# A vision-tower kernel: two levels of patches transposed straight from their gather tiles, padding rows stored from another queue

## The chip, the cores and the metric

The kernel runs on one core of one Trainium2 chip. The metric is the device time of one execution in microseconds (us). The work is float32, apart from attention's split operands, which are bfloat16.

## The reference, cut to what matters

Sixteen images of 3 x 64 x 64 are cut into patches of 1, 2 and 4 pixels, put into the order of a Hilbert curve, grouped 16 to a token and projected. The levels with fewer tokens are stretched to 256 tokens by linear interpolation, the three are concatenated and fused. One attention layer and a mixture of 16 experts follow. The change touches the levels alone.

```
def _level(x, idx, W, b, p, gp):
    t = x.reshape(Bsz, C, h, p, h, p).transpose(0, 2, 4, 3, 5, 1).reshape(Bsz, h * h, p * p * C)
    t = t[:, idx]
    t = t.reshape(Bsz, h * h // gp, gp * p * p * C)
    return t @ W.T + b
outs = [_level(x, idx, W, b, p, GP) for idx, W, b, p in Ws]
outs = [outs[0]] + [_interp_linear(o, n_tokens) for o in outs[1:]]
y = jnp.concatenate(outs, axis=-1)
h = y @ Wf.T + bf
h = h + attention(layernorm(h))
h = h + experts(layernorm(h))      # top 2 of 16
```

## The kernel before, in words

Five instruction streams are written by hand, one per engine, and meet at semaphores; what stands in a stream is done in that order. There are three stages: a start, a loop over the 16 images with the steps of several images interleaved (`over_images`, steps from -3 on), and the experts. Only the start is changed.

**The start.** GpSimd (POOL) gathers the patches with 42 indirect DMAs into the memory `pixels`: two for level 2 (`g2`, 128 partitions x 768), eight for level 1 (`g1r`, 192 each), 32 for level 0 (`g0`, 48 each). Seven waits at six places (`at == 9` to `at == 29`) stand among the 32; they name results of other engines, though no gather reads or overwrites these. Behind the last gather POOL stores two tiles of padding rows (`padt`, `padt2`, 1.7 MB each) to `slot_rows`.

TensorE (PE) multiplies the levels' weights with their part of the fusing weight (`fold`), so that each level needs one product: `w2f`, `w1f`, `w0f`; ScalarE (ACT) and VectorE (DVE) copy these out of PSUM (`BK`, eight banks). Level 2 then goes from `g2` through DRAM (`g2_d`, L864 and L869) to come back with a token's patches in one row; PE transposes (`level2`, L892), ACT copies, PE multiplies (L938), DVE adds the bias (`o2s`, L1596). Level 1 goes the same way (`g1_d`, L871 and L873), is split over two halves of the partitions by DVE (`g1t`, L1587), transposed, copied and multiplied (`level1`, L947); four pairs of ACT copies (L1337) put the result into `hrow`. Level 2's result goes through DRAM too (`o2_d`, L875), back into `hrow` (L879, semaphore `ld_o2`).

**Into the loop.** ACT's first step (`f_xs`, L1404) waits for all 32 gathers (`ga0`) and stands behind the eight L1337 copies. PE waits for these copies (`act_o1`), `dve_wf` and `ld_o2`; then five unit products (`keep`, L958: a product with the identity, result unused), the transposes of the first image (`f_xT`, L892) and its interpolation (`f_h`, L968). ACT also stores the experts' biases: L1328 and L1329, of which the second writes 2048 rows from one DRAM tensor to another.

SyncE (SP) issues loads and the DRAM trips. Its later stores and loads of the loop are behind all of that on the same queue.

Of the kernel before, what the change touches and what calls it, by code (L numbers as in the profile page):

```python
# [15 lines left out]
def vit_tower(nc, x0, x1, x2, w0t, w1t, w2t, b012, wft, bf, idx0, idx1, idx2, w_qkv, w_out, b_out, ln_g, ln_b,  # L16
# [5 lines left out]
    P = 128  # L22
# [24 lines left out]
    NX1, NX2 = X1 // KH, X2 // P  # L47
    G1, B2 = GP // NX1, P // T2
    assert X0 + T2 + T1 == P
# [23 lines left out]
    g1_d = nc.dram_tensor("level1_patches", (idx1.shape[0], x1.shape[1]), fp32).ap()  # L73
    g2_d = nc.dram_tensor("level2_patches", (B, idx2.shape[0], C2), fp32).ap()
# [12 lines left out]
    with ctx:  # L87
# [22 lines left out]
        w2s = sb("w2s", [P, NX2, EM])  # L110
# [54 lines left out]
        g1 = carve(pixels, n_pixels)([T1, GP, B * C1])  # L165
# [14 lines left out]
        x2r = early([P, B // B2, X2])  # L180
        x2Ts = early([P, B // B2, NX2, P])
# [27 lines left out]
        g1t = under_qs([P, B // 2, X1])  # L209
        under_qs([P, B // 2, X1])  # L210
        padt2 = under_qs([P, PR, RW])
        x1Ts = under_qs([KH, B // 2, NX1, P])
        w2f = sb("w2f", [P, NX2, E])
# [101 lines left out]
        def hidden(t):  # L315

            if t < NEARLY:
# [8 lines left out]
                 "pe_wT act_wT pe_wf act_wf dve_wf dve_g1 dve_b pe_x2T_ act_x2T_ pe_o2 dve_o2 st_o2 ld_x2 ld_o2 pe_x1T_ act_x1T_ pe_o1 act_o1 st_g2 st_g1 ld_g1 st_qA0 st_qA1 st_qB0 st_qB1 ld_qk0 ld_qk1 ld_mx0 ld_mx1 pool_var1 pool_var2 pool_var3 pool_ln pool_h2 pool_r "  # L326
# [3 lines left out]
                 "out_done dve_lane st_bias m_b0 m_b1 m_b2 r_hot").split()  # L330
# [39 lines left out]

        def wait_prev(eng, which, count):

            if not (isinstance(count, int) and count <= 0):
                eng.wait_ge(which, count)


        def moe_loads(sp):
# [4 lines left out]
            def rows(t):  # L382
                at = sp.value_load(rowi[0:1, t:t + 1], min_val=0, max_val=NE * SEG + P * PR - P)
                if t == 0:
                    for p in range(2):
                        sp.wait_ge(s[f"st_id{p}"], 16 * TOPK * TT * ((SEEN + 1 - p) // 2) + 16)
                wait_prev(sp, s["m_xT"], t - NB + 1)
                sp.dma_start(xt[t % NB][:, :], slot_d[ds(at, P), :]).then_inc(s[f"m_x{t % NB}"], 16)
# [395 lines left out]
        def _(sp):  # L784
            sp.dma_start(i2[:, :], idx2.rearrange("(p c) -> p c", p=P)).then_inc(s["ld_idx2"], 16)
            sp.dma_start(i1[:, :], idx1.rearrange("(p c) -> p c", p=P)).then_inc(s["ld_idx1"], 16)
# [73 lines left out]
            by_image = g2_d.rearrange("b (p c) n -> c p b n", p=P)  # L860
            rows = g2_d.rearrange("(k b) (t g) n -> k (b t) (g n)", b=B2, g=GP)
            sp.wait_ge(s["ga2"], 16 * (T2 * GP // P))
            for c in range(T2 * GP // P):
                sp.dma_start(by_image[c], g2[:, c, :].rearrange("p (b n) -> p b n", n=C2)).then_inc(s["st_g2"], 16)  # L864
            for dst, src in behind_rows:
                sp.dma_start(dst, src).then_inc(s["ld_const"], 16)
            sp.wait_ge(s["st_g2"], 16 * (T2 * GP // P))
            for k in range(B // B2):
                sp.dma_start(x2r[:, k, :], rows[k]).then_inc(s["ld_x2"], 16)  # L869
            sp.wait_ge(s["ga1"], 16 * (T1 * GP // P))  # L870
            sp.dma_start(g1_d.rearrange("(p c) n -> p c n", p=P), g1r[:, :, :]).then_inc(s["st_g1"], 16)  # L871
            sp.wait_ge(s["st_g1"], 16)
            sp.dma_start(g1[:, :, :], g1_d.rearrange("(t g) n -> t g n", g=GP)).then_inc(s["ld_g1"], 16)  # L873
# [3 lines left out]
            sp.wait_ge(s["dve_g1"], 1)  # L877
# [10 lines left out]
        def _(pe):  # L888
# [5 lines left out]

            def fold():
                flat = BK[:, 0:2, :].rearrange("p b n -> p (b n)")
                for c in range(NX2):
# [6 lines left out]
                for c in range(NX2):  # L904
                    nc.tensor.matmul(BK[:, 2 + c // 2, c % 2 * E:(c % 2 + 1) * E], wT[:, c * P:(c + 1) * P], wf[:, 2, :],
                                     start=True, stop=True)
                for c in range(NX1):
                    at = X2 + c * KH
                    nc.tensor.matmul(BK[0:KH, 5, c * E:(c + 1) * E], wT[:, at:at + KH], wf[:, 1, :], start=True, stop=True)
                for p in range(2):  # L910
                    nc.tensor.matmul(BK[LV0[p], 6, 0:E], wT[:, X2 + X1:X2 + X1 + X0], wf[:, 0, :], start=True, stop=True)
                pe.wait_ge(s["dve_b"], 1)
                for l in range(3):
                    last = nc.tensor.matmul(BK[:, 6, E:2 * E], brep[:, l, :], wf[:, l, :], start=(l == 0), stop=(l == 2))
                for c in range(FC):
                    last = transpose(BK[:, 7, c * NE:(c + 1) * NE], b1r[:, c * P:(c + 1) * P], NE)
                last.then_inc(s["pe_wf"], 1)

            def level2():
                pe.wait_ge(s["ld_x2"], 16 * (B // B2))  # L920
                pe.wait_ge(s["act_wf"], 1)
                for k in range(B // B2):
                    for c in range(NX2):
                        at = k * NX2 + c
                        last = transpose(BK[:, at // 4, at % 4 * P:(at % 4 + 1) * P], x2r[:, k, c * P:(c + 1) * P], P)
                last.then_inc(s["pe_x2T_"], 1)
                pe.wait_ge(s["dve_wf"], 1)
                pe.wait_ge(s["dve_g1"], 1)
                for b in range(B // 2):
                    for c in range(NX1):  # L930
                        at = b * NX1 + c
                        last = transpose(BK[0:KH, 3 + at // 4, at % 4 * P:(at % 4 + 1) * P],
                                         g1t[:, b, c * KH:(c + 1) * KH], P)
                last.then_inc(s["pe_x1T_"], 1)
# [1212 lines left out]
```

## Time and profile before

| | us |
|---|---|
| runs, median of 3 (lowest, highest) | 773.23 (769.38, 773.40) |
| the profiled execution | 771.73 |
| its span, first to last instruction | 769.7 |
| first `f_xs` copy (L1404) starts | 67.85 |
| first `f_xT` transposes (L892) start, by the timeline (the chain, after the end of the products: 71.45) | 71.24 |

PE is busy 91% of the span, DVE 59%, ACT 48%, POOL 50%. The start is the part in which PE is not: in the page's forty slices of some 19 us its busy tenths read 3, 5, 5, 4, 7 and then 9 nearly throughout.

A row of a timeline has the start, the duration, the engine (SPq or ACTq: the engine's sequencer issuing a DMA), the line, the operation, what is written and read, and in brackets how long the engine was idle before it and what ended that. A float32 product appears as two records.

### The profile page before, as it was taken

Reading aid. Unit: us, or ns where it says so; the run is one execution under the profiler, and the core shown is the slowest. Engines: PE = TensorE matmul, PEld = TensorE weight load, DVE = VectorE, ACT = ScalarE, POOL = GpSimd, SP = SyncE. Lnnn points to the kernel's source line nnn. Section 1 sums busy time; section 2 is a strip of 40 time slices with the busy share of each in tenths; the row PEclk is TensorE's granted clock in tenths of the full one; section 3 lists DMA queues with packets and bytes.
Section 4 is the critical chain, followed back from the end, with each engine's and each line's share of the span. In section 5 each row is a group of like instructions: output and inputs, shape, how many; then the busy total and the mean of one; then the engine's idle time right before and its main releaser. Section 6 shows DMA issues by size and latency. Waiting matters only on the chain.

```text
span 769.7 us, 22571 instructions
## 1 busy us (share of the span) xinstructions
PE 697.1 (91%) x7799; PEld 604.2 (78%) x7799; DVE 453.2 (59%) x1321; ACT 367.7 (48%) x882; POOL 386.9 (50%) x599
## 2 busy tenths in 40 slices
PE   3554799999999999999889899999999999999996
PEld 3353676777777777777667888999999999998995
DVE  7400156788888888888886564444444444443448
ACT  1121236666666666666664333344334354343353
POOL 7573212457777777777675544333433433433322
PEclk9996979999999999999999999999999999999999
DMA  8686434444444444444419552847527543569569
GB/s 188 164 123 185 104 82 96 101 98 115 116 109 112 115 115 115 115 114 112 121 37 274 161 128 73 253 114 218 154 71 198 154 118 86 152 182 275 158 208 340
DMA packets 96842, 110.76 MB, mean 144 GB/s; under 512 B 18465, under 2 KB 85106, under 8 KB 96434
## 3 DMA queue, kind: packets, MB, share of 16 engines
q1 hardware_dynamic: 79250, 79.64, 40.7%
q0 software_dynamic: 11792, 27.18, 11.9%
q10 hardware_dynamic: 5712, 2.79, 2.2%
q8 instruction: 52, 0.85, 0.5%
q14 instruction: 36, 0.29, 0.1%
HBM read 142.22 MB, written 33.96 MB: 229 GB/s over the span
## 4 chain that ended last, share of the span: by engine, by line
PE 34%; issue 32%; POOL 10%; DVE 9%; SPq 3%; DMA 3%; POOLq 3%; another core or an unknown queue 2%; ACT 2%; DVEq 0%; ACTq 0%
PE BK L1038 5%; PE BK L986 5%; POOL pixels L774 5%; PE BK L1006 4%; PE BK L892 4%; PE BK L1027 4%; POOLq L773 3%; PE BK L994 2%; POOL pair_rows L764 2%; PE BK L1066 2%; PE BK L968 2%; PE BK L1083 2%; POOL slot_rows L1996 1%; DVE hr L758 1%
## 5 line engine op out<-in xcount | busy, mean ns | idle before, releaser
L544 ACT ACTIVATE pixels<-BK,shared 128x128 f32<-128x128 f32 x474 | 130.8, 375 | 197.6 <-PE BK L501 152.0
L501 PE MATMUL BK<-pixels,shared 64*128 64x128 f32 x2844 | 177.1, 275 | 4.2 <-issue 2.5
L501 PEld LDWEIGHTS BK<-pixels,shared 64*128 64x128 f32 x2844 | 171.3, 189 | 8.1 <-issue 7.7
L764 POOL DMA_INDIRECT pair_rows<-pixels x79 | 78.3, 992 | 197.4 <-DVE pixels L727 173.6
L520 PE MATMUL BK<-shared,pixels 64*128 64x192 f32 x1752 | 161.9, 330 | 2.5 <-DVE pixels L727 1.3
L520 PEld LDWEIGHTS BK<-shared,pixels 64*128 64x128 f32 x1752 | 143.8, 189 | 4.9 <-issue 4.7
L1643 DVE TENSOR_REDUCE negmax<-BK 128x6 f32<-128x1536 f32 x64 | 112.4, 1757 | 26.3 <-PE BK L1006 24.3
L1384 ACT ACTIVATE shared<-BK 128x1536 f32<-128x1536 f32 x64 | 92.7, 1448 | 7.4 <-PE BK L1027 6.3
L1996 POOL DMA_INDIRECT slot_rows<-xr,adr x64 | 64.7, 1011 | 37.7 <-issue 14.6
L713 DVE TENSOR_TENSOR pixels<-pixels 128x1 int32<-128x1 f32 x60 | 9.6, 160 | 106.3 <-PE BK L487 106.3
L1006 PE MATMUL BK<-shared 96*128 96x256 bf16 x384 | 54.7, 280 | 3.1 <-DMA shared<-qk_parts 2.0
L1027 PE MATMUL BK<-shared 99*128 99x256 bf16 x384 | 52.6, 273 | 1.1 <-ACT shared L1384 1.0
L1038 PE MATMUL BK<-shared,v 128*32 128x256 f32 x768 | 51.2, 385 | 1.0 <-ACT oT L1390 1.0
L1951 POOL TENSOR_TENSOR shared<-shared 128x512 bf16<-128x512 f32 (+1 forms) x32 | 29.3, 915 | 45.3 <-ACT shared L1365 44.9
L726 DVE TENSOR_TENSOR pixels<-BK,shared 128x192 f32<-128x192 f32 x73 | 26.1, 357 | 43.8 <-PE BK L520 41.7
L1006 PEld LDWEIGHTS BK<-shared 96*128 96x128 bf16 x384 | 35.2, 99 | 14.9 <-DVE negmax L1643 4.9
L1027 PEld LDWEIGHTS BK<-shared 99*128 99x128 bf16 x384 | 34.9, 97 | 12.2 <-ACT shared L1384 4.2
L1929 POOL DMA_INDIRECT pixels<-x,i x32 | 31.7, 991 | 16.1 <-issue 9.5
L774 POOL DMA_DIRECT2D pixels<-slot_rows x64 | 37.0, 578 | 4.2 <-issue 4.1
L1603 DVE BATCH_NORM_STATS2 st<-hr 128x6 f32 (+1 forms) x64 | 19.5, 347 | 31.2 <-ACT hr L1410 31.2
L1390 ACT ACTIVATE oT<-BK 128x256 f32<-128x256 f32 x48 | 18.3, 381 | 39.6 <-PE BK L1038 39.6
L1945 POOL TENSOR_TENSOR rs<-var,mhalf 128x2 f32<-128x2 f32 x48 | 34.0, 709 | 3.8
(245 smaller groups left out, 1097.2 us busy)
## 6 DMA issues: line engine op xcount, KB each, us to landing
shared<-ew SPq DMA_DIRECT2D x150, 288.0 KB
shared<-ew SPq DMA_DIRECT2D x75, 576.0 KB
shared<-qk_parts SPq DMA_DIRECT2D x112, 96.0 KB
shared<-expert_biases SPq DMA_DIRECT2D x75, 99.0 KB
pixels<-slot_rows POOLq DMA_DIRECT2D x64, 104.0 KB
qk_parts<-shared SPq DMA_DIRECT2D x32, 192.0 KB, 2.0
shared<-qk_parts SPq DMA_DIRECT2D x16, 288.0 KB
shared<-pair_rows SPq DMA_DIRECT2D x12, 384.0 KB, 8.6
```

Of the source, the lines that this page charges most:

```text
L501: last = nc.tensor.matmul(hidden(t)[h * HC + c], w1h[w][rows, (k + h) % NK, c * P:(c + 1) * P], xtT[p][rows, k, :], start=(c == 0 and k == ...
L520: last = nc.tensor.matmul(Y[h], hT[p][rows, c * P:(c + 1) * P], w2b[w][rows, c, :], start=(c == 0), stop=(c == FC - 1))
L544: last = nc.scalar.activation(hT[p][:, c * P:(c + 1) * P], hidden(t)[c], ACT.Gelu, bias=bias[w][:, c:c + 1])
L764: nc.gpsimd.indirect_dma_start(pair_d, bass.IndirectOffsetOnAxis(t_dst[:, t:t + 1], 0), ysum[t % NB][:, :], None).then_inc(s[f"m_sc{t % NB ...
L774: nc.gpsimd.dma_start(xt[t % NB][:, :], slot_d[ds(at, P), :]).then_inc(s[f"m_f{t % NB}"], 16)
L986: last = nc.tensor.matmul(dst[:, c % 2 * T:(c % 2 + 1) * T], wqkv[:, k, c * P:(c + 1) * P], x1T_[p][:, k, :], start=(k == 0), stop=(k == 1))
L1006: last = nc.tensor.matmul(S[:, a, t * T:(t + 1) * T], qs[p][0:KS, h, t * P:(t + 1) * P], ks[p][0:KS, h, :], start=True, stop=True)
L1027: last = nc.tensor.matmul(dst[:, a, t * T:(t + 1) * T], ks[p][:, h, t * P:(t + 1) * P], qs[p][:, h, :], start=True, stop=True)
L1038: last = nc.tensor.matmul(dst[32 * a:32 * a + 32, 0:T], v[p][:, t, GU * g + a, :], pT[:, GU * g + a, t * T:(t + 1) * T], start=(t == 0), s ...
L1384: nc.scalar.activation(pT[:, HU * u:HU * u + HU, :], src[:, :, :], ACT.Exp).then_inc(s["act_exp"], 1)
L1643: nc.vector.tensor_reduce(negmax[:, :, HU * u:HU * u + HU].rearrange("p t h -> p h t"), S[:, :, :].rearrange("p a (t k) -> p a t k", t=TT) ...
L1996: nc.gpsimd.indirect_dma_start(slot_d, bass.IndirectOffsetOnAxis(adr[p][:, k, t:t + 1], 0), xr[p][:, t, k, :], None).then_inc(s[f"st_id{p} ...
```

## The change

Level 2 and level 1 no longer go through DRAM on the way in. One ACT copy (`g2t`) and one DVE copy (`g1t`) put each image's patches side by side; PE transposes 128 x 96 pieces from these, eight times for each half. The index rows of level 1 are loaded by two DMAs, so that a token's halves lie on fitting partitions. `NX2` is now 8 pieces of 96 rows in place of 6 of 128. The copies out of PSUM are split: `pe_wf` is raised after the level-1 weights and again at the end, `x2Ts` and `x1Ts` are copied in two halves each. `b1T` moves from ACT to DVE, and ACT's bias stores go behind the level-1 copies. The output of level 2 has bank 0, level 1's banks 2 to 5, and level 1 no longer waits for `dve_o2`.

The padding is split: 15 of 16 parts of each tile are stored by SP ahead of the level-2 rows, the last part stays with POOL behind the gathers. POOL's waits are five, at 10, 13, 17, 22 and 27. PE does 22 unit products between `act_o1` and `ld_o2`.

```diff
             def level1():
-                pe.wait_ge(s["act_x1T_"], 1)
-                pe.wait_ge(s["dve_o2"], 1)
                 for b in range(B // 2):
+                    pe.wait_ge(s["act_x1T_"], b // 4 + 1)
...
                 pe.wait_ge(s["act_o1"], B // 4)
+                keep(22)
                 pe.wait_ge(s["dve_wf"], 2)
                 pe.wait_ge(s["ld_o2"], 32)
...
             def copies():
+                act.wait_ge(s["ga2"], 16 * (T2 * GP // P))
+                nc.scalar.activation(g2t[:, :, :].rearrange("p b (c n) -> p c b n", n=C2),
+                                     g2[:, :, :].rearrange("p c (b n) -> p c b n", n=C2), ACT.Copy).then_inc(s["act_g2"], 1)
                 act.wait_ge(s["pe_wT"], 1)
...
+            dve.wait_ge(s["ga1"], 16 * G1)
+            nc.vector.tensor_copy(g1t[:, :, :].rearrange("p b (g c) -> p g b c", c=C1),
+                                  g1r[:, :, :].rearrange("p g (b c) -> p g b c", c=C1)).then_inc(s["dve_g1"], 1)
             lanes()
...
                     at = c * GP + g
-                    if at == 9:
-                        pool.wait_ge(s["act_wf"], 2)
+                    if at == 10:
+                        pool.wait_ge(s["act_x2T_"], 1)
...
+                    if at == 27:
+                        pool.wait_ge(s["act_o1"], 4)
```

**SP, from the last interpolation loads to the loop's first stores.** Before: the level-2 patches stored, constants, patches loaded back, the same for level 1, then level 2's result.

```order
L813 DMA hl<-c_interp 64x256 x2
L864 DMA level_patches<-pixels 128x16x48 [waits ga2]
L864 DMA level_patches<-pixels 128x16x48
L866 DMA wqkv<-w_qkv 96x2x576
```
```order
L866 DMA lnb_b<-ln_b 128x192
L869 DMA shared<-level_patches 128x768 [waits st_g2]
L869 DMA shared<-level_patches 128x768
L871 DMA level_patches<-pixels 128x1536 [waits ga1]
L873 DMA pixels<-level_patches 64x3072 [waits st_g1]
L875 DMA level_rows<-shared 128x2x192 [waits dve_o2]
```

And now:

```order
L866 DMA lnb_b<-ln_b 128x192
L371 DMA slot_rows<-padt 15x8x3328 [waits dve_init]
L371 DMA slot_rows<-shared 120x3328
L873 DMA level_rows<-shared 128x2x192 [waits dve_o2]
L876 DMA pixels<-level_rows 16x8x192 [waits st_o2]
```

Six DMAs of the two trips are gone, the padding stands in their place, and the constants no longer queue behind `ga2`.

**POOL, the level-0 gathers** (`pixels<-x,i`; each row is one wait and the gathers up to the next). Before:

```order
L1929 DMA pixels<-x,i 128x48 [waits ld_idx0]
L1929 DMA pixels<-x,i 128x48 x8
L1929 DMA pixels<-x,i 128x48 [waits dve_wf,act_wf]
L1929 DMA pixels<-x,i 128x48 x2
L1929 DMA pixels<-x,i 128x48 [waits act_x2T_]
L1929 DMA pixels<-x,i 128x48 x4
L1929 DMA pixels<-x,i 128x48 [waits dve_g1]
```

The last six rows of the gathers now, with what follows them:

```order
L1936 DMA pixels<-x,i 128x48 [waits act_x1T_]
L1936 DMA pixels<-x,i 128x48 x4
L1936 DMA pixels<-x,i 128x48 [waits dve_o2]
L1936 DMA pixels<-x,i 128x48 x4
L1936 DMA pixels<-x,i 128x48 [waits act_o1]
L1936 DMA pixels<-x,i 128x48 x4
L371 DMA slot_rows<-padt 8x3328 [waits dve_init]
```

The wait for the folded weights ahead of the tenth gather is gone (the first is now for `act_x2T_`, ahead of the eleventh), and the last one, ahead of the final five, is for the level-1 copies in place of `ld_o2`.

**PE, from the folded weights to level 2's products**, now:

```order
L915 MATMUL BK<-wf,wT 96x192 x2
L889 MATMUL BK<-ident,shared 96x128 [waits act_g2]
L889 MATMUL BK<-ident,shared 96x128 x7
L919 MATMUL BK<-wf,wT 48x192 x2
L922 MATMUL BK<-wf,brep 128x192 [waits dve_b]
L922 MATMUL BK<-wf,brep 128x192 x2
L889 MATMUL BK<-ident,b1r 128x16 x6
L889 MATMUL BK<-ident,shared 96x128 [waits act_wf]
```

The first eight transposes of level 2 have moved in between the folded weights and the biases; all of level 2's stood behind `b1r` and a wait for `ld_x2` before.

## Rows read from the trace of the kernel before

**Rows 1.** Chain that ended last, 44 to 72 us: start, us, what.
```profile
49.46 6.09 another core or an unknown queue
...
56.55 10.27 another core or an unknown queue
...
67.88 3.56 PE BK L958 x10
71.45 0.37 PE BK L892 x2
```
**Rows 2.** Timeline of POOL, 0 to 75 us.
```profile
25.65 0.94 POOL L1929 DMA_INDIRECT pixels<-x,i  x1 [0.30 <-issue]
33.28 0.94 POOL L1929 DMA_INDIRECT pixels<-x,i  x1 [6.69 <-DVE w0f L1583]
34.53 1.71 POOL L1929 DMA_INDIRECT pixels<-x,i  x1 [0.31 <-issue]
...
62.29 0.94 POOL L1929 DMA_INDIRECT pixels<-x,i  x1 [0.30 <-issue]
```
**Rows 3.** Timeline of ACT, 0 to 75 us.
```profile
30.76 1.13 ACT L1318 ACTIVATE w2f<-BK 128x1152 f32<-128x1152 f32 x1 [16.10 <-remote]
...
35.24 1.45 ACT L1325 ACTIVATE shared<-BK 128x1536 f32<-128x1536 f32 x1 [2.83 <-PE BK L892]
...
35.75 0.98 ACTq L1329 DMA_DIRECT2D expert_biases<-eb  x1
...
66.85 0.98 ACT L1337 ACTIVATE pixels<-BK 64x384 f32<-64x384 f32 x2 [10.29 <-remote]
67.85 0.28 ACT L1404 ACTIVATE xs<-pixels 128x96 f32<-128x96 f32 x1
```
**Rows 4.** Timeline of PE, 0 to 75 us.
```profile
14.71 4.21 PE L905 MATMUL BK<-wf,wT 64*128 64x192 f32 x12 [1.09 <-issue]
...
20.13 0.88 PE L911 MATMUL BK<-wf,wT 64*48 64x192 f32 x4
...
23.15 0.82 PE L892 MATMUL BK<-ident,b1r 16*128 16x16 f32 x6
...
36.26 3.62 PE L892 MATMUL BK<-ident,shared 128*96 128x128 f32 x16 [1.05 <-DVE shared L1587]
39.67 4.66 PE L938 MATMUL BK<-w2f,shared 128*128 128x192 f32 x24
45.08 5.44 PE L947 MATMUL BK<-w1f,shared 96*128 96x192 f32 x32 [0.74 <-DVE shared L1596]
```
**Rows 5.** Timeline of DVE, 0 to 75 us.
```profile
19.44 1.62 DVE L1537 MEMSET xr<- 128x832 f32 x2
...
28.14 0.15 DVE L1570 TENSOR_SCALAR lane_i<-pid 128x1 int32<-128x1 f32 x1 [2.77 <-remote]
...
34.19 1.92 DVE L1587 COPY shared<-pixels 64x1536 f32<-64x1536 f32 x2 [1.69 <-DMA pixels<-level_patches]
36.21 1.93 DVE L1593 COPY pixels<-w0f 48x1536 f32<-48x1536 f32 x2
44.37 0.56 DVE L1596 TENSOR_TENSOR shared<-BK,hbias 128x384 f32<-128x384 f32 x1 [6.23 <-PE BK L938]
```
**Rows 6.** Timeline of SP's queue, 0 to 75 us.
```profile
54.17 0.80 SPq L879 DMA_DIRECT2D pixels<-level_rows  x2
```
**Rows 7.** DMA issues, 0 to 75 us: KB each, median us to landing.
```profile
i<-idx SPq DMA_DIRECT2D x1, 1.0 KB, 1.8
```
**Rows 8.** DMA queues, 41 to 48 us: packets, MB, share of 16 engines (the only queue).
```profile
q10 hardware_dynamic: 1245, 0.96, 109.7%
```
**Rows 9.** DMA queues, 64 to 78 us, the same columns.
```profile
q0 software_dynamic: 313, 3.42, 84.3%
```
**Rows 10.** Stretches: us, busy us (instructions) per engine, granted PE clock, DMA share, GB/s.
```profile
54.00:56.00 2.00, 0.00 (x0) 0.00 (x0) 0.00 (x0) 0.42 (x1) 1.43 (x2) 0.63 0.42 98
...
96.00:106.00 10.00, 9.38 (x34) 6.91 (x32) 6.04 (x6) 1.67 (x4) 1.51 (x5) 0.51 0.43 98
```

More of the change, by code:

```diff
@@ L369, in half, with padding @@
             return (i - p) // 2
+        def padding(eng, rows, to, low, high):
+            n = P // NE
+            return eng.dma_start(to[low:high], rows[low * n:high * n, :, :].rearrange("p r c -> p (r c)"))
         def wait_prev(eng, which, count):
@@ L858, in step @@
                     a_mx(i, p, 1)
[L860 to L864, printed above, removed]
             for dst, src in behind_rows:
                 sp.dma_start(dst, src).then_inc(s["ld_const"], 16)
[L867 to L873, printed above, removed]
+            sp.wait_ge(s["dve_init"], 5)
+            padding(sp, padt, slot_d[0:NE * SEG, :].rearrange("(e s) c -> e s c", e=NE)[:, 0:P, :]
+                    .rearrange("e (b r) c -> e b (r c)", r=PR), 0, NE - 1).then_inc(s["st_pad"], 16)
+            padding(sp, padt2, slot_d[NE * SEG:NE * SEG + P * PR, :].rearrange("(e b r) c -> e b (r c)", r=PR, e=NE), 0, NE - 1) \
+                .then_inc(s["st_pad"], 16)
             sp.wait_ge(s["dve_o2"], 1)
@@ L917, in fold @@
                 last.then_inc(s["pe_wf"], 1)
             def level2():
-                pe.wait_ge(s["ld_x2"], 16 * (B // B2))
-                pe.wait_ge(s["act_wf"], 1)
+                images2(1)
+                pe.wait_ge(s["dve_g1"], 1)
+                for h in range(2):
+                    if h:
+                        pe.wait_ge(s["act_wf"], 2)
+                        pe.wait_ge(s["dve_wf"], 1)
+                    for b in range(h * B2, (h + 1) * B2):
+                        pair = BK[0:KH, 4 + b // 4, :].rearrange("p (k c a t) -> p k c a t", k=2, c=NX1, a=2)
+                        last = transpose(pair[:, b % 4 // 2, :, b % 2, :], g1t[:, b, :], P)
+                    last.then_inc(s["pe_x1T_"], 1)
@@ L922, in level2 @@
                 for k in range(B // B2):
+                    pe.wait_ge(s["act_x2T_"], k + 1)
                     for c in range(NX2):
[L924 to L933, printed above, removed]
@@ L934, in level2 @@
-                last.then_inc(s["pe_x1T_"], 1)
-                pe.wait_ge(s["act_x2T_"], 1)
-                for k in range(B // B2):
-                    for c in range(NX2):
-                        last = nc.tensor.matmul(BK[:, 7, k * E:(k + 1) * E], x2Ts[:, k, c, :], w2f[:, c, :],
+                        last = nc.tensor.matmul(BK[:, 0, k * E:(k + 1) * E], x2Ts[:, k * P:(k + 1) * P, c], w2f[:, c, :],
                                                 start=(c == 0), stop=(c == NX2 - 1))
@@ L1987, in b_vid @@
             def b_vid(j, p):
+                pool.wait_ge(s["st_pad"], 32)
                 pool.wait_ge(s[f"st_id{p}"], 16 * TOPK * TT * half(j, p) + 16)
```

117 lines of the change are left out of this document (61 added, 56 removed).

## The prediction

> **What bounds the kernel now.** I read the page's slices first: PE is dense from the fifth slice on, so an engine-bound loop follows a start in which PE mostly waits. The change lies in the start alone; the loop's code keeps its order. So the question is by how much the loop's first work, the transposes of image 0, moves from 71.45 [rows 1]; what the loop then does should shift with it, us for us.
>
> Second, the chain that ended last, between 44 and 72 us [rows 1]: two pieces of 6.09 and 10.27 us belong to no engine of the core, then come five unit products (3.56) and the transposes. ACT's timeline shows whose pieces these are: the copies of level 1's last quarters. The last pair runs at 66.85 after 10.29 us idle, ended by "remote" [rows 3], although the products it waits for ended at 50.52 by their records (45.08 + 5.44) [rows 4]. The same happened earlier: the `w2f` copy started at 30.76 [rows 3], 6.8 us after PE's last record of the fold at 23.97 [rows 4], and a small DVE step waited 2.77 us for its own engine's flag [rows 5]. So three hand-overs were late for a reason that the trace does not name. All three delays begin while POOL issues gathers in a row.
>
> Third, POOL's timeline. Gathers go out every 1.25 us; one pause of 6.69 us, for `dve_wf`, is the echo of the late hand-over [rows 2]. The last gather's issue ends at 63.23. The `f_xs` copy at 67.85 [rows 3] stands directly behind the late pair, so the gathers had landed by then; of the time after 63.23 at most 4.6 us is landing. Two things therefore end close together: gathers (63.2 plus landing) and the late copies (67.8).
>
> **The change part by part.** All times are of the profiled execution, 771.7; the median of the runs is 1.5 above it.
>
> *POOL's gathers.* Without the pause, 6.69 shrinks to the usual 0.30: -6.4. Two gathers (one is shown) that met a pair of DVE's float32 copies took 1.71 in place of 0.94 [rows 2, 5]. The new copy for `g1t`, one of 128 partitions for two of 64, will fall on a gather as the old pair did: nothing to add, 0.8 at most if it touches a second one. The last issue then ends at 63.2 - 6.4 = 56.8. Landing costs between 0 and 4.6; I take 1.8, the landing of the index rows [rows 7]. `f_xs` could start at 58.6.
>
> The rule of the Trainium skill that bears on this is in "SBUF — State Buffer", section "SBUF: two separate sides": a DMA issued from POOL is held while a VectorE copy with the shared port runs, until it ends. The rows agree in kind, with 0.77 us a gather beside two copies of 0.96. By the rule the old pair would hold POOL for 1.9 and the one new copy for 1.0, and the sum below would be -10.4; by the rows pair and copy cost alike, and it is -9.5.
>
> *Do the five waits hold POOL?* PE's part of the weights: eight products of 96 columns in place of six, each 0.70 (4.21 / 6) [rows 4], +1.4; one more DMA issue on SP ahead of the weights, +0.4 (an estimate from the even spacing of SP's issues); but the flag is now raised ahead of the 3.84 us between 20.13 and 23.97. So the weights are ready at about 23.97 - 3.84 + 1.8 = 21.9. ACT's copies: `w2f`, 1536 columns, 1.45 [rows 3], `w1f` 0.5, the first half of `x2Ts` 1.0 (two thirds of 1.45). `act_x2T_` comes at 24.9; the eleventh gather is reached at 25.65 + 2.5 = 28.2 [rows 2]. No hold. PE behind it: eight transposes at 0.23 (3.62 / 16) to 23.7, the 3.84 to 27.5, eight and sixteen more transposes to 32.9, sixteen level-2 products at 0.39 (4.66 / 12) to 39.1, or at 0.70 to 44.1, sixteen of level 1 in 5.4 to 44.5 or 49.5 [rows 4], the last copies 1.0: `act_o1` at 45.5 to 50.5. The 28th gather is reached at 56.8 - 0.9 - 5.0 = 50.9. No hold either, if hand-overs are prompt. If the first is as late as before (30.76), `act_x2T_` comes at 33.7 and every later gather with it: +5.5. I take 2.8, the delay of the shortest late hand-over [rows 5], as the cause is open and the first hand-over comes two us sooner: `f_xs` at 61.4.
>
> *Unit products.* 22 at 0.34 (5.44 / 16) are 7.5 us; they end at 53 to 58 when PE is still at its full clock. They lie beside the gathers and cost nothing. If that cover goes, because `act_o1` comes late, they cost up to 9.4: five at half clock, 3.56 as before [rows 1], then 17 at 0.34. Their gain: the granted clock fell between 54 and 56 after PE had stopped at 50.5 [rows 10], and the five products and the first steps of the loop ran at 1.2 GHz. Kept at 2.4 GHz the five take 1.7, done before `f_xs`: they leave the path. From `f_xs` to the transposes it was 3.6 us and is then about 0.5.
>
> *Level-2 rows.* `dve_o2` comes at 39.7 to 44.7 (44.93 before [rows 5]). The store was answered only at 54.17 [rows 6], as the bias rows filled all engines: from 41 to 48 their queue was the only one with packets, 109.7% of the sixteen engines [rows 8], though POOL went on gathering every 1.25 us. Ahead of the store there is now the padding: 3.42 MB took 84.3% of 14 us, 11.8 us [rows 9], issued once DVE's setup is done, near 22.7 (an estimate: its last fill ended at 21.1 [rows 5]), so done by about 35. The bias rows start at 33 to 39 against 35.75 [rows 3] and end up to 4 us later. `ld_o2` lands at 56 to 62; five products behind it are 1.7. I take 58, equal to before: not last.
>
> *Removed trips, padding.* The two DRAM trips ended at 34.19 for level 1 [rows 5]; both are off PE's path now and are in the sum through PE's times. POOL's padding ran at 64 to 78 beside steps that used little DMA: nothing to be had there. The added waits for the padding flag are met near 36, long before the loop asks.
>
> *Sum.* Transposes of image 0 at 61.4 + 0.5 = 61.9 against 71.45: -9.5, which is -6.4 from the pause, +2.8 for a hand-over still late, -2.8 from `f_xs` no longer behind the late pair, -3.1 from the products that leave the path. 771.7 - 9.5 = 762.2 for a profiled run, **763.7** with the 1.5 of the median.
>
> **The rivals.**
> *Slower: the last copies come late as before and now hold POOL.* Before, the last pair ran at 66.85 whatever POOL did, and the gathers were not behind it. Now five gathers and 22 products are. With the pair at 66.85 the copies end at 67.8, the last five gathers go out until 74.1 and land at 75.9, the products, begun at half clock, end at 77.2, five more 1.7: 78.9, +7.5, so 779.2, or 780.7 for the median. It decides from `act_o1` at 60.3 on (60.3 + 9.4 + 1.7 = 71.4). For it speaks that the trace gives no cause that the change removes; against it that the pair came 3.6 us after POOL's last gather, and that POOL's wait makes such a pause at 50.9 already. Chance 0.16.
> *No change.* The pair is late by some 8 to 12 us and its copies end at 58 to 62; by the same working the transposes then start at 69.1 to 73.1, 770.9 to 774.9 for the median. Or ordinary runs lack the late hand-overs, so that POOL's pause was never there, and only the 3.1 us of the products are won: 770. About 772; chance 0.15.
> *The first hand-over is as late as before.* +5.5 in place of 2.8: 766.4. Chance 0.17.
> *The store behind padding and bias rows ends last.* `ld_o2` at 62, five products: 63.7, so 765.5. Chance 0.10.
>
> **How the numbers follow.** The forecast has the remaining 0.42. Its best end is without a late hand-over: `ld_o2` at 58 and five products, 59.7, so 761.5. Below that lies the half-clock stretch at 96 to 106 [rows 10]: 9.4 us of work at 0.51, some 4.7 of it if another phase of the clock spares it, 756.8. The range is 758 to 778; it leaves out that luck and most of the slower case. Faster by over 0.5% (below 769.4; about what a measurement can tell from no change) are the forecast, the late first hand-over and the store, 0.69, less 0.02 for their tails: 0.67. Within 0.5%: 0.15 and some of these tails, 0.16. Slower: 0.17.
>
> **What would show it.** Right: POOL's largest pause under 4 us, last gather issued before 61, `f_xs` at 58 to 64 with the unit products ended before it, the five products at 0.34. Wrong: a "remote" idle of ACT at the level-1 copies that ends after 60 with POOL pausing at its 28th gather; PE's 22 products on the chain that ended last; `ld_o2` the last wait of PE; or a loop that starts 8 us sooner and ends no sooner.

## The result and the profile after

The changed kernel takes 774.46 us (median of 30 runs, 770.41 to 779.02) where the kernel before takes 769.58 beside it (30 runs, 764.58 to 775.62): a ratio of 1.0057, 95% interval 1.0036 to 1.0078. It is slower by 0.57%; 763.7 was forecast. The prediction counted from a median of 3 runs of the kernel before, 773.23; beside the changed kernel its median is 3.65 us lower, so what was forecast as -9.5 us measured +4.9. The profiled execution took 768.89 us with a span of 766.9, quicker than all 30, so the times are compared by the many runs and the traces by what stands where.

The chain that ended last, of the kernel after, 44 to 75 us (start, us, what); it answers to [rows 1].

```profile
46.22 5.70 PE BK L949 x32
...
52.92 6.08 another core or an unknown queue
...
61.53 0.49 ACT pixels L1346
...
62.07 10.76 PE BK L961 x54
72.83 0.23 PE BK L889 x2
```

The transposes of image 0 stand at 72.83, against 71.45 before: 1.4 us later, where 9.5 us earlier was forecast. The piece of no engine is there again, now ahead of the last copies of level 1 (L1346), and behind those copies stand 22 unit products and the usual five (L961, two records each), 10.76 us.

POOL's timeline after, 22 to 70 us (start, us, engine, line, operation, idle before and what ended it), for [rows 2]; L1936 are the gathers of level 0.

```profile
24.43 1.33 POOL L1936 DMA_INDIRECT pixels<-x,i  x1 [0.30 <-issue]
...
34.76 1.11 POOL L1936 DMA_INDIRECT pixels<-x,i  x1 [6.50 <-ACT shared L1331]
...
54.94 0.95 POOL L1936 DMA_INDIRECT pixels<-x,i  x1 [0.30 <-issue]
62.29 0.95 POOL L1936 DMA_INDIRECT pixels<-x,i  x1 [6.40 <-ACT pixels L1346]
...
67.30 0.94 POOL L1936 DMA_INDIRECT pixels<-x,i  x1 [0.30 <-issue]
```

One pause of 6.69 us has become two, 6.50 and 6.40, both at waits that the prediction had down as met: the one for the first half of `x2Ts` (L1331) and the one for the level-1 copies. The last gather's issue ends at 68.24, before at 63.23.

ACT's timeline after, for [rows 3]: L1324 is the `w2f` copy, L1331 the first half of `x2Ts`, L1346 the level-1 copies, L1414 the patches' copy `f_xs`.

```profile
31.75 1.45 ACT L1324 ACTIVATE w2f<-BK 96x1536 f32<-96x1536 f32 x1 [15.47 <-remote]
...
51.94 0.98 ACT L1346 ACTIVATE pixels<-BK 64x384 f32<-64x384 f32 x2 [12.37 <-PE BK L949]
59.02 3.00 ACT L1346 ACTIVATE pixels<-BK 64x384 f32<-64x384 f32 x6 [6.10 <-remote]
69.83 0.28 ACT L1414 ACTIVATE xs<-pixels 128x96 f32<-128x96 f32 x1 [7.81 <-DMA pixels<-x,i]
```

PE's timeline after, for [rows 4]: L915 are the last products that `w2f` and `w1f` wait for, L949 the products of level 1.

```profile
21.56 1.48 PE L915 MATMUL BK<-wf,wT 64*96 64x192 f32 x4
...
46.06 5.36 PE L949 MATMUL BK<-w1f,shared 96*128 96x192 f32 x32
62.07 10.76 PE L961 MATMUL BK<-lng_b,ident 128*128 128x192 f32 x54 [10.65 <-ACT pixels L1346]
```

The `w2f` copy starts 8.7 us after its products, which ended at 23.04; three pairs of level-1 copies start at 59.02 although the products ended at 51.42. Either begins three to four us behind the end of the last gather ahead of a pause: 28.27 to 31.75, and 55.89 to 59.02. Before it was much the same: 26.59 to 30.76, and 63.23 to 66.85 [rows 2, 3]. The trips through DRAM are gone as meant, and this did not matter.

DVE's timeline after, for [rows 5]: the `g1t` copy, ten us earlier than the pair of before, and behind it steps of 0.15 us that wait for no other engine's work.

```profile
23.95 1.00 DVE L1590 COPY shared<-pixels 128x1536 f32<-128x1536 f32 x1
27.40 0.15 DVE L1580 TENSOR_SCALAR lane_i<-pid 128x1 int32<-128x1 f32 x1 [2.44 <-remote]
29.51 0.15 DVE L1581 TENSOR_SCALAR lane_i<-lane_i 128x1 int32<-128x1 int32 x1 [1.96 <-issue]
30.89 0.15 DVE L1582 CAST lane<-lane_i 128x1 f32<-128x1 int32 x1 [1.23 <-DVE lane_i L1581]
```

They come two and one and a half us apart, which I read at first as late flags.

### The profile page after: what moved, and what is told of

Read it like the earlier page. It is cut to its first block, busy times and chain, and to the rows that moved or that the text cites. A ratio compares the mean times of both kernels' runs of the same rounds, so it can differ in the third digit from the quotient of the medians.

```text
span 766.9 us, 22697 instructions
## 1 busy us (share of the span) xinstructions
PE 701.2 (91%) x7859; PEld 609.6 (79%) x7859; DVE 453.2 (59%) x1321; ACT 370.9 (48%) x884; POOL 386.3 (50%) x599
## 4 chain that ended last, share of the span: by engine, by line
issue 33%; PE 31%; POOL 11%; DVE 10%; POOLq 4%; DMA 3%; another core or an unknown queue 3%; ACT 3%; SPq 2%; DVEq 0%; ACTq 0%
PE BK L989 5%; POOL pixels L777 5%; PE BK L1041 4%; PE BK L889 4%; PE BK L1030 4%; PE BK L1009 4%; POOLq L776 3%; POOL pair_rows L767 2%; PE BK L1069 2%; PE BK L997 2%; POOL slot_rows L2003 2%; DVE hr L761 1%; DVE hr L756 1%; PE BK L961 1%
## 5 line engine op out<-in xcount | busy, mean ns | idle before, releaser
L504 PE MATMUL BK<-pixels,shared 64*128 64x128 f32 x2844 | 175.0, 273 | 2.9 <-issue 0.9
L504 PEld LDWEIGHTS BK<-pixels,shared 64*128 64x128 f32 x2844 | 169.4, 188 | 6.6 <-issue 5.1
L523 PE MATMUL BK<-shared,pixels 64*128 64x192 f32 x1752 | 159.9, 328 | 1.4 <-DVE pixels L730 1.4
L523 PEld LDWEIGHTS BK<-shared,pixels 64*128 64x128 f32 x1752 | 142.2, 187 | 2.9 <-issue 2.8
L1009 PE MATMUL BK<-shared 96*128 96x256 bf16 x384 | 52.8, 273 | 4.1 <-DVE negmax L1653 2.4
L1936 POOL DMA_INDIRECT pixels<-x,i x32 | 30.8, 963 | 22.0 <-issue 9.1
## 6 DMA issues: line engine op xcount, KB each, us to landing
shared<-pair_rows SPq DMA_DIRECT2D x12, 384.0 KB, 11.1
```

The source lines that it names most:

```text
L504: last = nc.tensor.matmul(hidden(t)[h * HC + c], w1h[w][rows, (k + h) % NK, c * P:(c + 1) * P], xtT[p][rows, k, :], start=(c == 0 and k == ...
L523: last = nc.tensor.matmul(Y[h], hT[p][rows, c * P:(c + 1) * P], w2b[w][rows, c, :], start=(c == 0), stop=(c == FC - 1))
L1009: last = nc.tensor.matmul(S[:, a, t * T:(t + 1) * T], qs[p][0:KS, h, t * P:(t + 1) * P], ks[p][0:KS, h, :], start=True, stop=True)
```

## The experiments

Theory H, formed on the two traces: while GpSimd issues gathers in a row, hand-overs between the other engines are held, and go through three to four us after it stops. Theory D: the transfers that fill the DMA engines hold them.

**The five waits taken out.**

```diff
-                    if at == 10:
-                        pool.wait_ge(s["act_x2T_"], 1)
...
-                    if at == 27:
-                        pool.wait_ge(s["act_o1"], 4)
```

> The changed kernel without POOL's five waits among the level-0 gathers. Theory H (hand-overs between engines are held while POOL issues gathers in a row, and come 3 to 4 us after it stops: 30.76 and 66.85 before and 31.75 and 59.02 after the change all lie 3.1 to 4.2 us behind the end of the last gather ahead of a pause): POOL issues all 42 gathers to about 56.6, the w2f copy then starts at 59 to 61, and the first transposes of image 0 at about 95: some 20 us slower than the changed kernel. Theory D (the hand-overs are late because of DMA traffic, whatever POOL does): the w2f copy stays near 31.8, the gathers end at 56.6, the transposes come at 66 to 70: 3 to 7 us faster than the changed kernel.

791.73 us, a ratio of 1.0331 (1.0248 to 1.0414). ACT's timeline, the same lines:

```profile
51.51 1.45 ACT L1324 ACTIVATE w2f<-BK 96x1536 f32<-96x1536 f32 x1 [35.73 <-remote]
...
62.05 1.93 ACT L1331 ACTIVATE shared<-BK 96x1024 f32<-96x1024 f32 x2 [8.72 <-remote]
...
74.81 0.98 ACT L1346 ACTIVATE pixels<-BK 64x384 f32<-64x384 f32 x2 [8.16 <-PE BK L949]
```

GpSimd issued without a break until 55.86; `w2f` came 29 us after its products (22.54), `x2Ts` at 62.05, and once that was through everything went in its usual pace. The transposes stood at 88.63, where H had 95. So a wait in GpSimd's row of gathers is not what costs: it is what lets the others go. The hold is not total (`w2f` got through at 51.5), and the end came 6.2 us after the last gather instead of three to four. D falls, by the time and by the load of the DMA engines in the middle of the hold (us, busy us and instructions of PE, PEld, DVE, ACT, POOL, granted clock, DMA share, GB/s):

```profile
44.00:50.00 6.00, 0.00 (x0) 0.00 (x0) 0.00 (x0) 0.00 (x0) 4.47 (x6) 1.00 0.12 22
```

They were 12% busy there, with nothing but the gathers, and no engine but GpSimd got on.

**The last wait alone taken out.**

```diff
-                    if at == 27:
-                        pool.wait_ge(s["act_o1"], 4)
```

> The changed kernel without the last of POOL's waits (the one for the level-1 copies ahead of the 28th level-0 gather). Theory H: the gathers run on to about 62, the last three pairs of level-1 copies come at about 65.5 in place of 59.0, the 22 products behind them end near 78: transposes of image 0 at 77 to 80 against 72.7, so 5 to 7 us slower than the changed kernel. Theory D: the copies stay at 59.0, the products at 62.07 and the transposes at 72.7: no difference.

778.77 us, 1.0167 (1.009 to 1.0243). GpSimd's gathers ended at 62.34, the last two pairs ran at

```profile
66.13 1.99 ACT L1346 ACTIVATE pixels<-BK 64x384 f32<-64x384 f32 x4 [10.97 <-remote]
```

3.8 us later, and the unit products behind them moved the transposes to 79.95. As H said, with 3.8 us after the last gather once more.

**The 22 unit products taken out.**

```diff
-                keep(22)
```

> The changed kernel without the 22 unit products. They ran from 62.07 to 72.67 on the chain that ended last, so without them the transposes wait for the f_xs copy at 69.83: at 70.2, 2.5 us earlier, with PE at 1.2 GHz at that time. If the products pay by the clock, as their place suggests, the loop's first steps give these 2.5 us back and the time is that of the changed kernel; if they only cost, it is 2 to 3 us faster. H and D expect the same.

773.01 us, 1.0084 (1.0044 to 1.0124): no gain over the changed kernel, although the transposes came at 69.09, 3.6 us earlier. PE's timeline and two of the stretches (columns as above):

```profile
61.15 3.57 PE L960 MATMUL BK<-lng_b,ident 128*128 128x192 f32 x10 [10.12 <-ACT pixels L1345]
69.09 0.62 PE L889 MATMUL BK<-ident,xs 128*48 128x128 f32 x2 [4.37 <-ACT xs L1413]
```

```profile
69.00:75.00 6.00, 5.91 (x19) 5.53 (x20) 1.31 (x6) 0.91 (x3) 0.93 (x2) 0.50 0.17 19
96.00:109.00 13.00, 12.39 (x45) 9.23 (x45) 7.86 (x9) 2.41 (x6) 2.40 (x7) 0.50 0.34 80
```

The changed kernel over its own front, the same view:

```profile
56.00:66.00 10.00, 3.93 (x13) 3.93 (x14) 0.00 (x0) 2.91 (x6) 2.84 (x3) 0.52 0.37 70
66.00:76.00 10.00, 9.86 (x62) 9.50 (x61) 0.83 (x4) 1.15 (x3) 3.03 (x4) 1.00 0.26 30
76.00:762.00 686.00, 654.71 (x7647) 567.45 (x7645) 428.24 (x1266) 356.31 (x864) 343.41 (x540) 1.00 0.53 142
```

Without the products TensorE idled 4.4 us ahead of the transposes, and the granted clock was 0.50, that is 1.2 GHz, in the loop's first steps; with them it was 1.00 from 66 on. TensorE was busy for 5.91 us of that stretch, of which 2.4 GHz would have saved up to 3.0 (an estimate, one half), against the 3.6 that were won: the products are worth about their price at this place. The stretch from 96 to 109 costs up to 6.2 more by the same estimate, but that it comes from the missing products is not shown. The run with the early pause below has the 22 products and a part of such a stretch:

```profile
96.00:106.00 10.00, 8.55 (x47) 6.93 (x46) 7.49 (x10) 2.41 (x6) 2.46 (x8) 0.83 0.44 102
```

**The padding back on GpSimd.**

```diff
-            sp.wait_ge(s["dve_init"], 5)
-            padding(sp, padt, ...
-            padding(sp, padt2, ...
```

> The changed kernel with both padding stores whole on POOL behind the gathers again. Theory H: the copies come as before, 3 to 4 us after POOL pauses at its 28th gather: f_xs at 69 to 70, transposes at 72.7, within 1 us of the changed kernel. Theory D: the bias rows are no longer behind 3.1 MB of padding and end some 5 us sooner (58 to 53), the copies come with them at about 54, f_xs at 65, transposes at 67 to 68: 5 us faster.

775.76 us, 1.0137 (1.0055 to 1.022; four runs). `w2f` at 31.96, the pairs at 48.93, 55.28 and 59.57, the transposes at 72.44: the front is that of the changed kernel. The 3.2 MB of padding ahead of the level-2 rows (15 of 16 parts of 3.42 [rows 9]) are not the cause.

**Before, with the last wait alone.** The wait for the level-2 rows in front of gather 30 becomes the one for `act_o1` in front of gather 28.

```diff
-                    if at == 29:
-                        pool.wait_ge(s["ld_o2"], 32)
+                    if at == 27:
+                        pool.wait_ge(s["act_o1"], 4)
```

> The kernel before with one part of the change alone: in front of the 28th gather of the level-0 rows GpSimd waits for the four level-1 copies (act_o1 at 4), where it waited in front of the 30th for the level-2 rows. Theory H (a hand-over between other engines is held while GpSimd issues gathers in a row, and goes through three to four and a half us after the last one): the 27th gather ends near 58, the held copies run at 61 to 62 instead of 66.85, GpSimd pauses about 6 us, its last gathers end at 68 and the patches' copy stands at 69.5, transposes at 72 to 73, total +1 to +2. Rival L (the last copies are late for a reason of their own, a wait for level-1 products or the store of the rows): the copies stay at 66 to 67, GpSimd resumes at 67 and the transposes stand at 76 to 77, total +5.

767.57 us, 1.0014 (0.998 to 1.0047). ACT's timeline, L1337 the last pair, L1404 `f_xs`:

```profile
58.67 0.98 ACT L1337 ACTIVATE pixels<-BK 64x384 f32<-64x384 f32 x2 [2.58 <-remote]
67.41 0.28 ACT L1404 ACTIVATE xs<-pixels 128x96 f32<-128x96 f32 x1 [7.76 <-DMA pixels<-x,i]
```

The last pair comes 8.2 us earlier than [rows 3], 2.5 us after GpSimd's last gather ahead of the pause, which ended 7 us earlier: H in the other kernel too, and L falls. The pause was 3.73 us, shorter than I expected, and the transposes stood at 67.75 instead of 72 to 73. The time did not fall with them, as far as an interval of 0.34% to either side (2.6 us) can tell.

**The first pause earlier.**

```diff
-                    if at == 10:
+                    if at == 4:
                         pool.wait_ge(s["act_x2T_"], 1)
```

> The changed kernel with its first wait (act_x2T_ at 1) in front of the 5th level-0 gather instead of the 11th. The weights' products end at 23 in either. Theory H: GpSimd's fourth level-0 gather ends near 20.4, so nothing is held by then: ScalarE's w2f copy runs at 23.5 to 25 instead of 31.75, VectorE's lanes with it, GpSimd resumes at 26.5 to 28, and the products of level 1 end 7 us earlier; at the last wait the 23 gathers since end at 55 to 57 again, the copies that are held by then come at 58 to 60, GpSimd's last gathers end at 67 to 69 and the transposes stand at 71 to 73: total unchanged within 1 us. Rival F (what releases the copies at 31 is a time of its own, the end of the constants or of the first traffic, not GpSimd's pause): w2f stays at 31 to 32, GpSimd stands still for 14 us, transposes at 78 to 80, total +7.

769.72 us, 1.0076 (1.0039 to 1.0113). ACT's timeline:

```profile
22.79 1.45 ACT L1324 ACTIVATE w2f<-BK 96x1536 f32<-96x1536 f32 x1 [7.38 <-PE BK L915]
...
48.52 0.98 ACT L1346 ACTIVATE pixels<-BK 64x384 f32<-64x384 f32 x2 [6.01 <-remote]
57.62 1.99 ACT L1346 ACTIVATE pixels<-BK 64x384 f32<-64x384 f32 x4 [8.11 <-remote]
```

`w2f` starts where its products end, nine us earlier than in the changed kernel: the release follows GpSimd's pause and not a time of its own (F falls). The gathers then ran in a row from 25.80 and the next hold set in, so the last pairs came 2.6 us after gather 27 as ever, and the transposes stood at 71.00.

**One early pause only, and 60 unit products ahead of the copies.**

```diff
+                    if at == 4:
+                        pool.wait_ge(s["act_x2T_"], 1)
...
-                    if at == 27:
-                        pool.wait_ge(s["act_o1"], 4)
...
+                keep(60, BK[:, 7, :])
                 pe.wait_ge(s["act_o1"], B // 4)
-                keep(22)
```

> As the run with the early pause, and the last wait (act_o1) is gone from GpSimd, and the unit products, 60 of them into a bank that is free, stand ahead of TensorE's wait for the level-1 copies instead of 22 behind it. Theory H: one pause only, at 20 to 27; 28 gathers follow in a row and end at 61 to 63; copies of level 1 that are held go through 3 to 4 us after, at 64 to 66, and the transposes follow at 66 to 68 with no products in between, at a full clock: 5 to 6 us earlier than in the changed kernel, total 768 to 770. If the hold were only a matter of the last wait (rival W: GpSimd's waiting itself is what loses the time), the copies would be done by 56 and the transposes stand at 63 to 64.

786.09 us, 1.026 (1.0222 to 1.0298). The last two pairs came as H said, at 65.76, 4.2 us after the last gather, and W falls. But the products were to be hidden, and were not. PE's timeline:

```profile
53.11 0.48 PE L961 MATMUL BK<-lng_b,ident 128*128 128x192 f32 x1 [0.62 <-issue]
55.21 0.48 PE L961 MATMUL BK<-lng_b,ident 128*128 128x192 f32 x1 [1.62 <-issue]
56.62 0.48 PE L961 MATMUL BK<-lng_b,ident 128*128 128x192 f32 x1 [0.93 <-issue]
59.41 0.48 PE L961 MATMUL BK<-lng_b,ident 128*128 128x192 f32 x1 [2.31 <-issue]
...
63.61 0.48 PE L961 MATMUL BK<-lng_b,ident 128*128 128x192 f32 x1 [1.62 <-issue]
65.71 21.00 PE L961 MATMUL BK<-lng_b,ident 128*128 128x192 f32 x111 [1.62 <-issue]
```

This corrects H. These products wait for nothing and release nobody, yet from 48 on they were issued one at a time, 0.70, 1.4, 2.1 or 2.8 us apart, until 65.71, when the other hundred records followed at once. So it is not only the semaphore between two engines that is held: while GpSimd issues a long row of gathers, the other engines get their instructions late, each a multiple of 0.70 us after the one before. "Remote" in the timelines is then an engine waiting for its next instruction. Call this theory I. That TensorE had run out of loaded instructions is a rival to it that the trace does not bear out: the two queues that the profile calls "instruction" moved one packet between 44 and 64 us, at 50 to 52, and none from 52 to 66, when the hundred records began.

**The two DRAM tensors kept.** They are declared again and not used, so what lies behind them keeps its address.

```diff
+    g1_d = nc.dram_tensor("level1_patches", ...
+    g2_d = nc.dram_tensor("level2_patches", ...
```

> The changed kernel with the two DRAM tensors of the patches declared again, unused, so that all that lies behind them in DRAM has the address that it had before. In the two profiles the transposes come 1.4 us later after the change, but the medians of thirty runs differ by 4.9 us, so up to 3.5 us lie behind the front. Theory A (the shifted addresses cost in the body): total falls by 3 to 4 us against the changed kernel, a ratio of 1.001 to 1.002 to the kernel before. Theory C (the body is the same work, and what differs from run to run is the granted clock and the waits of the experts' first blocks): ratio 1.004 to 1.008 as for the changed kernel, and the body of this run lies within the spread of the other runs' bodies, 694 to 702 us behind the first transposes.

768.48 us, 1.0036 (1.0009 to 1.0064), an interval that overlaps the changed kernel's 1.0036 to 1.0078. The front was the changed kernel's (transposes at 71.91), the rest 692.4 us. The ratio lies between what the two theories expected and the rest below both; whether the addresses cost something small stays open.

**Both waits ahead of the hold.** GpSimd waits for `w2f` in front of gather 5 and for all level-1 copies in front of gather 19; 44 unit products.

```diff
-                    if at == 10:
-                        pool.wait_ge(s["act_x2T_"], 1)
+                    if at == 4:
+                        pool.wait_ge(s["act_wf"], 1)
...
-                    if at == 22:
-                        pool.wait_ge(s["dve_o2"], 1)
-                    if at == 27:
+                    if at == 18:
                         pool.wait_ge(s["act_o1"], 4)
...
-                keep(22)
+                keep(44)
```

> The changed kernel with the waits of GpSimd put ahead of the hold instead of behind it: act_wf at 1 in front of the 5th level-0 gather, act_o1 at 4 in front of the 19th instead of the 28th (the wait for the level-2 rows goes), and 44 unit products behind the level-1 copies instead of 22. Theory I (after some 13 to 17 gathers in a row the other engines get their instructions late, one in 0.70 us or a multiple, and a pause of GpSimd of four us ends it): the first pause ends at 24 to 25, the 14 gathers after it end at 42, level-1 products end at 44 to 45, the four pairs are copied by 46 to 48 with none held over 2 us, the last 14 gathers run from 47 to 64.5 with no engine held, the unit products fill 47 to 64, the patches' copy stands at 65 to 67 and the transposes at 65 to 67: 6 to 8 us earlier than in the changed kernel, total 766 to 769, a ratio of 0.995 to 1.000. Rival P (what counts is how many gathers have been issued in all, or the time): copies of level 1 are held to 55 or later as in the changed kernel, GpSimd stands still for 12 us at the second wait, transposes at 73 to 76, ratio 1.007 or more.

772.48 us, 1.0083 (1.0054 to 1.0111). All four pairs went in one piece from 44.77, 2.2 us after the last gather ahead of the pause, so P falls. GpSimd resumed at 49.04, two us late, and 14 us after that TensorE's products met the hold:

```profile
48.82 14.08 PE L961 MATMUL BK<-lng_b,ident 128*128 128x192 f32 x85 [2.34 <-ACT pixels L1346]
...
65.92 0.65 PE L961 MATMUL BK<-lng_b,ident 128*128 128x192 f32 x3 [2.07 <-issue]
67.34 0.42 PE L961 MATMUL BK<-lng_b,ident 128*128 128x192 f32 x1 [0.78 <-issue]
68.76 2.28 PE L961 MATMUL BK<-lng_b,ident 128*128 128x192 f32 x6 [1.00 <-issue]
```

The transposes came at 70.83 instead of 65 to 67, with `f_xs` at 67.73. My count of products was too large, and they stood on the path; theory I had the others free, not TensorE late again so soon.

**Second traces of both kernels.** No edit; kernel before:

> The kernel before, a second trace. The medians of thirty runs differ by 4.9 us, the first transposes of the two profiles by 1.4. Theory S (before's front is longer in its first profile than in most of its runs): the last level-1 copy comes at 57 to 64 instead of 66.85 and the transposes stand at 66 to 69 instead of 71.24. Theory C (the front is the same in every run, and the rest is the granted clock): last copy at 66 to 67, transposes at 71 to 72, and the body behind the transposes differs by its half-clock stretches.

It took 763.45 us: the last pair of level-1 copies at 65.05 and the transposes at 69.44, behind them 692.0 us of the span of 761.4, without the half-clock stretch at 96 to 106 of [rows 10]. So neither theory as put: the front was 1.8 us shorter, with the pair still late, and the rest 6.5 us shorter than the 698.5 of the first trace. Kernel after:

> The changed kernel, a second trace. Theory S: first transposes at 72 to 73 as in its first profile (the kernel with the tensors kept had them at 71.9), w2f copy at 31 to 32, three pairs at 58 to 60. Theory C: the same front, and a body behind it that is longer than the 694.2 us of the first profile by 2 to 6 us with half-clock stretches near 410 and 440.

769.07 us, transposes at 72.03, 695.0 us behind them against 694.2 in the first trace: the front repeats, as S has it, and the longer rest of C is not there. By two traces of each the change costs 2.0 us in the front (72.35 against 70.34 on the mean); of the 4.9 us between the medians the other 2.9 were not caught in a trace, and their cause stays open.

**Both waits ahead of the hold, and short.** As above, but the second for the first pair alone, and 28 products.

```diff
                     if at == 18:
-                        pool.wait_ge(s["act_o1"], 4)
+                        pool.wait_ge(s["act_o1"], 1)
...
-                keep(44)
+                keep(28)
```

> As the run with two early waits, with the second one for the first pair of level-1 copies (act_o1 at 1) instead of all four, and 28 unit products instead of 44. Theory I (late instructions after a long row of gathers, a pause of GpSimd resets it): GpSimd resumes at 45.5 to 46.5 instead of 49.04, the other three pairs follow at 46 to 49 unheld, its last gathers end at 62.5 to 64, the patches' copy stands at 64 to 65.5, the unit products run at a full clock from 48.8 to 58 and end ahead of the point from which TensorE's instructions came late (14 us behind the resumption), and the transposes stand at 65 to 67: 3 to 5 us ahead of the kernel before, of which a half-clock stretch behind the idle time takes back 2 to 3; ratio 0.996 to 1.001. Rival Q (a pause of 3.4 us is too short to end the hold): one or more pairs are held until 3 to 4 us behind the last gather, at 65 to 67, transposes at 68 to 70, ratio 1.003 or more.

767.35 us, a ratio of 0.9999 (0.9965 to 1.0033). POOL's timeline, then ACT's, then PE's, then one stretch:

```profile
24.77 0.94 POOL L1934 DMA_INDIRECT pixels<-x,i  x1 [4.37 <-ACT w2f L1324]
...
42.01 0.95 POOL L1934 DMA_INDIRECT pixels<-x,i  x1 [0.30 <-issue]
46.29 0.94 POOL L1934 DMA_INDIRECT pixels<-x,i  x1 [3.33 <-ACT pixels L1346]
```

```profile
45.04 4.00 ACT L1346 ACTIVATE pixels<-BK 64x384 f32<-64x384 f32 x8 [10.58 <-PE BK L949]
65.01 0.28 ACT L1414 ACTIVATE xs<-pixels 128x96 f32<-128x96 f32 x1 [15.97 <-DMA pixels<-x,i]
```

```profile
40.96 5.36 PE L949 MATMUL BK<-w1f,shared 96*128 96x192 f32 x32
...
65.34 0.62 PE L889 MATMUL BK<-ident,xs 128*48 128x128 f32 x2 [3.21 <-ACT xs L1414]
```

```profile
64.00:71.00 7.00, 5.52 (x18) 4.96 (x19) 0.87 (x4) 1.15 (x3) 1.43 (x4) 0.52 0.31 37
```

As theory I said: all four pairs go in one piece, so Q falls; the products met a half-clock stretch and ended at 62.1 in place of 58, ahead of `f_xs` all the same; the transposes stand at 65.34, seven us ahead of the changed kernel, and the whole 0.57% of loss is gone. One point is not as it said: the first pair was held. Its products are the first quarter of 5.36 us from 40.96, done near 42.3, and it came at 45.04, 2.1 us after the last gather had ended at 42.96; that made the pause 3.33. Fourteen gathers were enough for the hold to set in. Yet against the kernel before, whose transposes stand at 69.4 to 71.2, the time is the same. One part may be in the last row: TensorE idled 3.2 us ahead of the transposes and the loop's first steps ran at a granted clock of 0.52, which costs up to 2.8 us (an estimate, half of 5.52). Of the lead of 4.1 to 5.9 us that leaves 1.3 to 3.1, about what the interval of 0.34% to either side, 2.6 us, can tell. Nor is it sure that the clock gives any of the lead back: the first trace of the kernel before lost more at 96 to 106 [rows 10], where this run has 1.00. No version beat the kernel before.

## Why the prediction was wrong, by its own steps

- **Do the five waits hold POOL? "No hold"** is the step that failed, at both places. At the first, `act_x2T_` was put at 24.9 and 2.8 us were taken for a late hand-over; the copies came at 31.75, as late as the rival of the late first hand-over had them, and the pause was 6.50, 6.2 more than the usual 0.30, where that rival gave 5.5. At the second, `act_o1` was put at 45.5 to 50.5; it came at 62.02, and the pause was 6.40.
- The prediction saw that all three delays began while POOL issued gathers, and that the late pair came 3.6 us after the last one, but used this only as an argument against the slower rival: a wait would make the pause earlier. It does, and the pause itself then lasts until the copies are done. The step left out was to price the gap between a stop of POOL and the release at every wait (4.17 and 3.62 us in the trace at hand, 2.1 to 4.2 in 22 places of all traces), and to see that a wait placed behind the onset of the hold pays it in full.
- **-6.4 from the pause and +2.8 for a late hand-over**, -3.6 together, measured +5.0: the last issue ended at 68.24 in place of 63.23. The landing was right, 1.6 us to `f_xs` where 1.8 was taken.
- **-2.8 from `f_xs` no longer behind the late pair.** It does stand on the gathers now (its idle ends by their DMA), 1.6 us behind the last issue where it was 4.6 before: -3.0, near its size. But with the gathers late it stands at 69.83 instead of 61.4; before it was 67.85.
- **-3.1 from the unit products.** They were priced at up to 9.4 + 1.7 if `act_o1` came late, with 60.3 as the point from which this decides. It came at 62.02; 62.02 + 11.1 gives 73.1 for the transposes, and they stood at 72.83. From `f_xs` to the transposes it was 3.0 us instead of 0.5, and 3.6 before: -0.6 in place of -3.1. The loop's first steps, which the products were to keep at 2.4 GHz, had that in the kernel before too: its granted clock was 1.00 from 72 to 80.
- Together they make +1.4: 5.0 - 3.0 - 0.6.
- **The rival "no change"**, chance 0.15, is the one that came: it had the copies end at 58 to 62 (62.02), the transposes at 69.1 to 73.1 (72.83) and the median at 770.9 to 774.9 (774.46). That this reads as slower by 0.57% and not as no change is due to the 3.65 us between the two medians of the kernel before.
- **The slower rival** was right in the place, POOL's 28th gather, and wrong in what the copies wait for: it had the last pair at 66.85 whatever POOL did, and GpSimd's pause moved it to 61.04.
- Right: the weights (forecast 21.9, measured 23.04); `g1t` beside one gather; the level-2 rows and the padding, neither of which was last. That the time, 774.46, lies in the range of 758 to 778 is no merit of the working: the range takes in no change and a part of the slower case.
- On the gather that meets `g1t`'s copy: it took 1.33 us instead of 0.95, at 24.43, when the copy of 1.00 us had begun at 23.95. The Trainium skill, "SBUF — State Buffer", section "SBUF: two separate sides", has the issue held until such a copy ends; the copy ended at 24.95, which would make 0.52, and the issue lasted 0.38 longer than usual: the trace agrees in kind and is a little cheaper. In six other runs the one gather that met this copy took 1.19 to 2.02 us, so the cost is not a fixed one.
- Us for us, as the prediction assumed of the loop, the front's shift was not found in the time: with the transposes at 69.09, 67.75 and 65.34 three kernels took 1.0084, 1.0014 and 0.9999 of the kernel before. Only for the first is the gap between front and time clear of the interval. Part of it is the granted clock in the loop's first steps, behind an idle TensorE.

## What to carry to other kernels

When GpSimd issues a long row of indirect gathers, look on every other engine for starts that are late without a releaser; a wait in the row, placed ahead of the onset (here 10 to 20 gathers) and for something that is nearly ready, frees them at a small price (4.37 and 3.33 us in the last run), while one placed behind the onset pays the whole hold (6.50 and 6.40 in the changed kernel). Work put in "under" such a row, even work that waits for nothing, is not hidden from that point on. Price also what an idle stretch that a shorter front leaves may do to the granted clock behind it, not only the front.

## What the runs showed of the hardware

- In a row of gathers, one each 1.25 us, the other engines' instructions began to come late: at ScalarE's copies 13 gathers after a pause (the run with the early pause: pair two, whose products ended near 42, at 48.52), in the changed kernel its first pair came at 51.94, some 4 us late, with ten gathers issued when its products ended; at TensorE after 11, 17 and 20 in three runs. They then came in steps of 0.70 us or a multiple, as VectorE's small operations in the run without waits too, at 26.97, 28.38, 29.79, 30.50, 31.90 and 32.60. Why the steps have this length, and whether GpSimd's issuing or the gathers' own packets make them, was not tried: a pause stops both.
- The copies that were held, or the last group of them, started 2.1 to 4.2 us after the last gather ahead of a stop in 22 places, and 6.2 after it in the run without waits.
- A pause of 3.33 us was enough to start anew (last run): the other three pairs followed without a gap, and TensorE's products were issued without one from 49.09 to 61.60, until 13 gathers behind the pause.
- The granted clock was 0.50 to 0.52 in the loop's first steps after TensorE had idled 3.2 to 4.5 us in front of it (three runs). Idle time alone does not bring it down: in the run without waits TensorE stood still from 30.7 to 53.0, the granted clock stayed at 1.00, and the eight transposes at 53.01 took 1.94 us, as the eight at 22.47 had. The stretch at 96 to 106 of [rows 10] was not there in the second trace of the same kernel (1.00).
